# Mixture of experts after a vision model's mixer: centring and variance of a couple in quarters, two output banks, and another place for the centring

## The chip, the cores and the metric

One program on one core of a Trainium2 chip. The time is device microseconds (us) of one execution, the median of several. The engines are TensorE (PE; its weight loads PEld), VectorE (DVE), ScalarE (ACT), GpSimd (POOL) and SyncE (SP), which issues DMAs. Results of TensorE lie in eight banks `ps[:, 0..7, :]` of PSUM.

## The reference

A model in three parts: tokens from image patches, a selective scan in two directions, and a mixture of experts. Only the last is touched. With h of shape 16 x 2352 x 64:

```python
u = (h - mean(h)) / sqrt(var(h) + 1e-5)            # over the 64 channels
probs = softmax(u @ router_w.T)                    # 8 experts
rw, re = top_k(probs, 2);  rw = rw / sum(rw)
out = h + u
for e in range(8):
    y = gelu(u @ w1[e] + b1[e]) @ w2[e] + b2[e]
    out = out + combine[:, e:e+1] * y              # combine: rw at the chosen experts, else 0
```

## The kernel before

The images go in pairs: rows 0 to 63 hold the channels of one, rows 64 to 127 those of the other. A pair's 2352 tokens are 8 chunks of 294 columns (CK); two chunks are a couple, so a pair has four couples (j = 0 to 3) and the stage 32 of them. On each engine a loop over the 8 pairs holds the code of four couples; all order is written by hand, with semaphores between the engines, and each engine works in order, so that what stands behind a waiting instruction waits too.

For a couple c the main work is 8 steps: four pairs of experts for each of its two chunks. In a step, TensorE's `first` (L1266) makes two products of 64 rows x 128 columns into two banks, ScalarE's `gelu` (L1353) takes both banks (588 columns) into hid, VectorE's `scale` (L1475) multiplies them by the shares cb into hsc, and `second` (L1280) adds two products of 128 rows x 64 columns to the output bank BO, which the bias of the experts (L1276) has opened. `first` runs two steps ahead of ScalarE. After four steps `finish` (L1468) adds the residual and SyncE stores the chunk.

Between these steps later couples are prepared. In the code of couple c: `turn` (L1255) transposes the shares comb of couple c+1, VectorE's `spread` (L1462) copies them to comb_t, and SyncE writes comb_t to DRAM (comb_d, L1156), waits for that, and broadcasts it in eight DMAs into cb (L1161). Then it issues two loads of hx (L1172), chunks 2j and 2j+1 of the next pair, and, once the outputs are there, two stores (L1175). `logits` (L1246), `shift`, ten `choose` instructions and the four of `route` (L1446 to L1455) make the shares of couple c+2 on VectorE. `centre` (L1228) multiplies hx by a block matrix that removes the mean, VectorE copies the result to cen (L1394), ScalarE squares it (L1323), `variance` (L1236) averages the squares: this is couple c+3, in the middle of couple c, one chunk after the other through the one bank BV, for which ScalarE keeps the first chunk's variance aside (L1329). After the last Gelu of the couple ScalarE loads another function table (L1378), takes the exponential of the shifted logits (L1347), two logarithms (L1334, L1336) and one exponential (L1342) for the norm, and loads the Gelu table again with the next Gelu (ACT_TABLE_LOAD at L1353). From the norm GpSimd makes xn (L1200) and the residual (L1205).

Ahead of the loop three couples are prepared, one after the other (c = 0, 1, 2), and three `first` steps are made.

Of the kernel before, what the change touches and what calls it, by code (L numbers as in the profile page):

```python
# [6 lines left out]
F32 = mybir.dt.float32  # L7
# [44 lines left out]
    ("router", 128, 2 * NE), ("ew1", 128, 4 * 128), ("eb1", 128, 4), ("ew2", 128, 4 * D), ("eb2", 32, 4 * D),  # L52
# [9 lines left out]
def vit_tower(nc, x, wpack, out):  # L62
    with ExitStack() as top:
# [9 lines left out]
        comb_d = nc.dram_tensor("comb_d", (2, 4 * NE, CK), F32, kind="Internal").ap()  # L73
# [1016 lines left out]
def experts(nc, ps, sem, w, w3, h2_d, comb_d, out, v_eps):  # L1090
# [12 lines left out]
    with ExitStack() as ctx:  # L1103
        def sb(name, shape, dt=F32):
# [4 lines left out]
        comb_t = [sb(f"comb_t{k}", [4 * NE, CK]) for k in range(2)]  # L1109
        cb = [[sb(f"cb{k}_{s}", [128, 2, CK]) for s in range(STEPS)] for k in range(2)]  # L1110
        sq, osb = ([sb(f"{n}{k}", [128, CK]) for k in range(2)] for n in ("sqe", "oute"))
        var0 = sb("var0", [128, CK])
# [3 lines left out]
        comb = sb("comb", [TT, 2 * G * NE])  # L1116
# [4 lines left out]
        per_unit = dict(c_mm=1, sq=1, cen=1, v_mm=1, xn=1, res=1, h_mm=NQE, hid=NQE, scaled=NQE, l2_mm=NQE,  # L1121
                        o_done=1)
        per_couple = dict(var0=1, ln=2, rs=1, lg_mm=1, mx=1, shift=1, e=1, choose=CHOOSE, route=ROUTE,
                          tr_mm=1, comb_t=1)
# [19 lines left out]
        BV, BO, BT, BH = 0, 1, 2, 4  # L1144
# [8 lines left out]
        def _(sp):  # L1153
            def spread(cpl, b, writes):
# [3 lines left out]
                for s in range(STEPS):  # L1158
                    at = 2 * NE * (s // NQE) + 4 * (s % NQE)
                    rows = comb_d[b, at:at + 4, :].rearrange("(k im) t -> k (im t)", k=2)  # L1160
                    sp.dma_start(cb[b][s][:, :, :].rearrange("p a b -> p (a b)"),  # L1161
                                 rows.unsqueeze(0).to_broadcast([D, 2, 2 * CK])).then_inc(cb_in[b][s // NQE], 16)
# [22 lines left out]
        def _(pool):  # L1185
# [9 lines left out]
            def normalize(m, k, cpl):  # L1195
                pool.wait_ge(S["h_mm"], unit("h_mm", m - NCK, NQE))
                pool.wait_ge(S["res"], unit("res", m - NCK, 1))
                pool.wait_ge(S["cen"], unit("cen", m, 1))
# [23 lines left out]
        def _(pe):  # L1222
            def centre(m, k, loads, cpl):
                pe.wait_ge(hx_in[k // 2], 32 * loads)
                if k % 2 == 0:
                    pe.wait_ge(S["ln"], couple("ln", cpl - 1, 2))
                pe.wait_ge(S["cen"], unit("cen", m, 0))
                nc.tensor.matmul(ps[:, BV, 0:CK], w("cen"), hx[k][:, :], start=True, stop=True).then_inc(S["c_mm"], 1)  # L1228

            def variance(m, k, cpl):  # L1230
                if k % 2 == 0:
                    pe.wait_ge(S["cen"], unit("cen", m, 2))
                else:
                    pe.wait_ge(S["var0"], couple("var0", cpl, 1))
                pe.wait_ge(S["sq"], unit("sq", m, 1))
                nc.tensor.matmul(ps[:, BV, 0:CK], w("avg"), sq[k % 2][:, :], start=True, stop=True)\  # L1236
                    .then_inc(S["v_mm"], 1)

            def logits(m, k, cpl):

                pe.wait_ge(S["xn"], unit("xn", m, 2))
                pe.wait_ge(S["comb_t"], couple("comb_t", cpl - 1, 1))
                for u in range(2):
                    for t in range(NTT):
                        at = NE * (4 * t + 2 * u)
                        mm = nc.tensor.matmul(ps[0:TT, BT, at:at + 2 * NE], xn[k + u][:, TT * t:TT * t + TT],  # L1246
# [3 lines left out]
            def turn(cpl, read):  # L1250

                pe.wait_ge(S["shift"], couple("shift", read, 1))
                pe.wait_ge(S["route"], couple("route", cpl, ROUTE))
                for t in range(NTT):
                    mm = nc.tensor.transpose(ps[0:4 * NE, BT, TT * t:TT * t + TT],  # L1255
                                             comb[:, 4 * NE * t:4 * NE * t + 4 * NE], w("ident"))
                mm.then_inc(S["tr_mm"], 1)

# [11 lines left out]
            def second(n, j, s, c):  # L1270

                q, u = s % NQE, s // NQE
                if q == 0:
                    pe.wait_ge(S["o_done"], unit("o_done", n, u))
                    pe.wait_ge(S["comb_t"], couple("comb_t", c, 1))
                    nc.tensor.matmul(ps[:, BO, 0:CK], w3("eb2", 2)[:, u, :], comb_t[j % 2][:, :],  # L1276
                                     start=True, stop=False)
                pe.wait_ge(S["scaled"], unit("scaled", n, s + 1))
                for im in range(2):
                    mm = nc.tensor.matmul(ps[64 * im:64 * im + 64, BO, 0:CK], w3("ew2", 4)[:, q, :],  # L1280
# [4 lines left out]
            for c in range(3):  # L1285
                if c == 2:
                    turn(0, 0)
                if c > 0:
                    logits(2 * c - 2, 2 * c - 2, c - 1)
                for u in range(2):  # L1290
                    centre(2 * c + u, 2 * c + u, 1, c)
                for u in range(2):
                    variance(2 * c + u, 2 * c + u, c)
# [3 lines left out]
            with pe.Fori(0, PAIRS) as i:  # L1297
                for j in range(COUPLES):
                    c = i * COUPLES + j
                    n = i * NCK + 2 * j  # L1300
                    k6 = 2 * j + 6
                    for s in range(STEPS):
                        if s > 0:
                            first(n, j, s + 2)
                            second(n, j, s - 1, c)
                        if s == 0:
                            turn(c + 1, c + 1)
                        if s == 1:
                            logits(n + 4, (2 * j + 4) % NCK, c + 2)
                        if s in (2, 3):  # L1310
                            u = s - 2
                            centre(n + 6 + u, (k6 + u) % NCK, i + k6 // NCK + 1, c + 3)
                        if s in (4, 5):
                            variance(n + 2 + s, s - 4, c + 3)
# [298 lines left out]
```

## Time and profile before

| | us |
|---|---|
| median of 3 runs | 2070.78 (2068.21 to 2081.85) |
| the profiled execution | 2064.89 |
| its span | 2063.1 |
| busy over the span: PE, DVE, ACT, POOL | 1558.6, 1438.1, 1369.1, 1015.7 |
| mean granted clock of TensorE | 0.896 of full speed |

A busy time counts instructions from start to end, also where they overlap; two rows that follow each other without a wait are better read from start to start. What stands in brackets at a row's end is the time for which the engine stood before it, and who released it. A merged row, as of the two DMA issues, gives the first start and the whole time, and its x counts instructions; a product of float32 counts two. The last stage, of which this document tells, runs from 1426.9 us to the end.

### The profile page before, as it was taken

The page shows a single profiled execution, that of the slowest core. Times are in us where ns is not written, and L with a number is a line of the kernel's source. Part 1 is how long each engine was busy: PE and PEld are TensorE (multiplying, and loading weights), DVE is VectorE, ACT ScalarE, POOL GpSimd, SP SyncE. Part 2 cuts the span into 40 slices and gives each one's busy share as a digit, 9 for nine tenths or more (in the row PEclk, how much of TensorE's full clock was granted, in tenths as well). Part 3 has the DMA queues.
Part 4 walks back from the last instruction along what each step waited for, and adds up shares of the span by engine and source line. Part 5 has one row for each costly group of instructions (what it writes and reads, how often), then busy time and mean ns, then how long its engine had stood idle before and what let it go on. Part 6 is the DMA issues. An engine that isn't in the chain of part 4 may idle for free. (4 is left out here: it accounts for less than half of the span.)

```text
span 2063.1 us, 28840 instructions
## 1 busy us (share of the span) xinstructions
PE 1558.6 (76%) x7185; PEld 585.1 (28%) x7185; DVE 1438.1 (70%) x2196; ACT 1369.1 (66%) x1812; POOL 1015.7 (49%) x696
## 2 busy tenths in 40 slices
PE   6777437777777777776777777774889899889988
PEld 3333112222222222222222222222333333333433
DVE  3343128988898889888988898881466666666566
ACT  3667357776787778777877787771466656666566
POOL 2221138677877787777777877672122112221121
PEclk9999658899999899998999999896799999999999
DMA  4221169999999999999999999992445545445445
GB/s 152 78 78 58 43 152 216 242 241 243 241 245 237 242 240 247 237 247 237 246 236 249 235 246 234 249 239 76 144 150 170 174 164 174 151 164 178 156 149 172
DMA packets 131390, 393.67 MB, mean 191 GB/s; under 512 B 18657, under 2 KB 47873, under 8 KB 131073
## 3 DMA queue, kind: packets, MB, share of 16 engines
q10 hardware_dynamic: 37440, 209.28, 43.6%
q1 hardware_dynamic: 93888, 183.81, 30.0%
q14 instruction: 52, 0.42, 0.1%
q8 instruction: 10, 0.16, 0.0%
HBM read 329.26 MB, written 43.23 MB: 181 GB/s over the span
## 5 line engine op out<-in xcount | busy, mean ns | idle before, releaser
L718 POOL TENSOR_TENSOR cps<-dap,bcs 128x785 f32<-128x785 f32 x256 | 474.7, 1860 | 238.7 <-ACT dap L897 238.7
L1067 DVE TENSOR_TENSOR_SCAN ps<-dap,ps 128x786 f32<-128x786 f32 x256 | 458.9, 1793 | 55.1 <-ACT dap L894 55.0
L814 PE MATMUL ps<-chs,wsb 128*64 128x512 f32 (+1 forms) x1024 | 450.1, 568 | 60.8 <-ACT yall L962 59.3
L820 PE MATMUL ps<-cps,wdel 128*64 128x512 f32 (+1 forms) x1040 | 457.5, 569 | 2.7 <-ACT yall L962 2.7
L894 ACT ACTIVATE dap<-dts,aneg 128x786 f32<-128x786 f32 x257 | 242.8, 945 | 101.7 <-DVE dele L1077 89.7
L751 PE MATMUL ps<-stack,selbc 96*128 96x512 bf16 (+1 forms) x516 | 141.2, 357 | 223.0 <-DVE chs L1082 214.6
L1200 POOL TENSOR_TENSOR xn<-cene,rse 128x294 f32<-128x294 f32 x68 | 50.5, 763 | 509.2 <-ACT rse L1342 509.2
L897 ACT ACTIVATE dap<-dts,aneg 128x786 f32<-128x786 f32 x257 | 241.5, 940 | 58.8 <-POOL cps L718 58.8
L1353 ACT ACTIVATE hid<-ps,wsb 128x588 f32<-128x588 f32 x257 | 188.6, 746 | 136.8 <-PE ps L1266 136.3
L1047 DVE TENSOR_TENSOR ps<-ps,bcs 128x786 f32<-128x786 f32 x257 | 247.6, 963 | 37.9 <-PE ps L751 36.7
L1082 DVE TENSOR_TENSOR chs<-ps,bcs 128x785 f32<-128x785 f32 x256 | 247.7, 968 | 0.0
L1266 PE MATMUL ps<-xn,wsb 64*128 64x294 f32 x1036 | 202.6, 469 | 44.5 <-ACT hid L1353 44.5
L1475 DVE TENSOR_TENSOR hsc<-cb,hid 128x588 f32<-128x588 f32 x257 | 199.1, 775 | 41.9 <-ACT hid L1353 38.7
L814 PEld LDWEIGHTS ps<-chs,wsb 128*64 128x64 f32 x1024 | 129.4, 147 | 327.0 <-issue 234.0
L1280 PE MATMUL ps<-hsc,wsb 128*64 128x294 f32 x1024 | 186.0, 442 | 0.0
L751 PEld LDWEIGHTS ps<-stack,selbc 96*128 96x128 bf16 x516 | 32.9, 98 | 376.9 <-DVE chs L1082 300.4
L820 PEld LDWEIGHTS ps<-cps,wdel 128*64 128x64 f32 x1040 | 131.9, 147 | 7.3 <-issue 6.9
L1266 PEld LDWEIGHTS ps<-xn,wsb 64*128 64x128 f32 x1036 | 80.0, 189 | 136.2 <-ACT hid L1353 89.8
L962 ACT ACTIVATE yall<-ps 32x785 f32<-32x785 f32 x132 | 108.1, 819 | 10.5 <-PE ps L820 7.3
L166 POOL TENSOR_TENSOR xsq<-xin 96x1568 f32<-96x1568 f32 x16 | 45.4, 2857 | 133.1 <-DMA xin<-x_dram 133.1
L791 PE MATMUL ps<-xc,wsb 64*128 64x274 f32 (+1 forms) x272 | 78.5, 660 | 35.6 <-ACT bcs L945 27.1
L807 PE MATMUL ps<-fin,wsb 128*64 128x392 f32 x408 | 98.2, 615 | 9.0 <-issue 9.0
(172 smaller groups left out, 2446.2 us busy)
## 6 DMA issues: line engine op xcount, KB each, us to landing
dts<-dts_d ACTq DMA_DIRECT2D x260, 786.0 KB, 10.6
cb<-comb_d SPq DMA_DIRECT2D x264, 294.0 KB, 5.2
stack<-parts SPq DMA_DIRECT2D x204, 98.2 KB, 10.5
dts_d<-dtsb SPq DMA_DIRECT2D x17, 786.0 KB, 10.9
hx<-h_d SPq DMA_DIRECT2D x72, 147.0 KB, 4.9
h_d<-osb SPq DMA_DIRECT2D x102, 98.0 KB, 14.5
xin<-x_dram SPq DMA_DIRECT2D x16, 588.0 KB, 5.5
out_dram<-oute SPq DMA_DIRECT2D x64, 147.0 KB, 3.0
```

The lines of the kernel that those rows point to most:

```text
L718: tt(cp[t % 8][:, :], dap[k][:, 1, 0:TC], bcs[par][:, d, 1, 0:TC], ALU.mult)\
L814: return nc.tensor.matmul(ps[0:64, BY + a, 0:size], lhs, ch[t % 2][:, at:at + size], start=(t % NJ == 0), stop=(t % NJ == NJ - 1))
L820: return nc.tensor.matmul(ps[64:128, BY + a, 0:size], wdel[t // QJ % 2][:, 64 * j:64 * j + 64], cp[t % 8][:, at:at + size], start=(j == 0) ...
L894: nc.scalar.activation(dap[k][:, 0, :], dts[t % 4][:, 0, :], ACT.Exp, scale=aneg[:, t:t + 1])\
L897: nc.scalar.activation(dap[k][:, 1, :], dts[t % 4][:, 1, :], ACT.Exp, scale=aneg[:, t:t + 1])\
L1047: nc.vector.tensor_tensor(x, x, bcs[par][:, t // NJ, 0, :], ALU.mult).then_inc(T["dbx"], 1)
L1067: nc.vector.tensor_tensor_scan(x, dap[k][:, 0, :], x, 0.0, ALU.mult, ALU.add)\
L1082: nc.vector.tensor_tensor(ch[k][:, :], x[:, 0:TC], bcs[par][:, d, 1, 0:TC], ALU.mult)\
L1266: mm = nc.tensor.matmul(ps[:, BH + 2 * (s % 2) + im, 0:CK], w3("ew1", 4)[rows, q, :], xn[k][rows, :], start=True, stop=True)
L1280: mm = nc.tensor.matmul(ps[64 * im:64 * im + 64, BO, 0:CK], w3("ew2", 4)[:, q, :], scaled[s % 4][:, im, :], start=False, stop=(q == NQE - 1))
L1353: nc.scalar.activation(hid[s % 4][:, :, :], ps[:, b:b + 2, 0:CK], ACT.Gelu, bias=w("eb1")[:, q:q + 1]).then_inc(S["hid"], 1)
L1475: nc.vector.tensor_tensor(scaled[g % 4][:, :, :], cb[b][g % STEPS][:, :, :], hid[g % 4][:, :, :], ALU.mult)\
```

## The change

Centring and variance work on a couple at once. The block matrices have two 64 x 64 blocks, so each chunk's product is made in two products of 64 rows x 64 columns, four for the couple. For the second chunk the output halves are swapped (rows 0 to 63 give PSUM rows 64 to 127 and back), so that each of the four uses another quarter of the array; VectorE copies it back in two copies of 64 rows, and ScalarE squares straight from PSUM. BV now has two banks, 0 and 1, which logits (bank 0) and transposes (bank 1) share in turn, and one logarithm takes both. The output has two banks, 2 and 3, one for each chunk, and both are opened by a pair of bias products of 32 rows, for which the shares are transposed to 64 rows (comb_t, comb_d have 64 rows instead of 32).

The places change as well. `centre` is now of couple c+4 and stands at the end of couple c, behind the last `second` and ahead of the bias. `turn` comes after step 2, `logits` after step 3, `variance` (of c+3) after step 5. VectorE's `spread` comes after its third product, `shift` after the fourth; `finish` of the second chunk and the three copies come ahead of `route` and of the next couple's first product. SyncE's order is as before. Core of the diff:

```diff
-            def centre(m, k, loads, cpl):
-                pe.wait_ge(hx_in[k // 2], 32 * loads)
-                if k % 2 == 0:
-                    pe.wait_ge(S["ln"], couple("ln", cpl - 1, 2))
-                pe.wait_ge(S["cen"], unit("cen", m, 0))
-                nc.tensor.matmul(ps[:, BV, 0:CK], w("cen"), hx[k][:, :], start=True, stop=True).then_inc(S["c_mm"], 1)
+            def centre(j, loads, cpl):
+                pe.wait_ge(hx_in[j], 32 * loads)
+                pe.wait_ge(S["ln"], couple("ln", cpl - 1, 1))
+                pe.sem_inc(S["v_free"], 1)
+                for a in range(2):
+                    for u in range(2):
+                        mm = nc.tensor.matmul(ps[halves((a + u) % 2), BV + u, 0:CK], w("cen")[halves(a), halves(a)],
+                                              hx[2 * j + u][halves(a), :], start=True, stop=True)
+                mm.then_inc(S["c_mm"], 1)
...
+            def bias(n, b, cpl):
+                pe.wait_ge(S["comb_t"], couple("comb_t", cpl, 1))
+                pe.wait_ge(S["o_done"], unit("o_done", n, 0))
+                for u in range(2):
+                    rows = slice(32 * u, 32 * u + 32)
+                    nc.tensor.matmul(ps[:, BO + u, 0:CK], w("eb2")[rows, :], comb_t[b][rows, :],
+                                     start=True, stop=False)
...
-                    for s in range(STEPS):
-                        if s > 0:
-                            first(n, j, s + 2)
-                            second(n, j, s - 1, c)
-                        if s == 0:
-                            turn(c + 1, c + 1)
-                        if s == 1:
+                    for s in range(1, STEPS):
+                        first(n, j, s + 2)
+                        second(n, s - 1)
+                        if s == 2:
+                            turn(c + 1)
+                        if s == 3:
                             logits(n + 4, (2 * j + 4) % NCK, c + 2)
-                        if s in (2, 3):
-                            u = s - 2
-                            centre(n + 6 + u, (k6 + u) % NCK, i + k6 // NCK + 1, c + 3)
-                        if s in (4, 5):
-                            variance(n + 2 + s, s - 4, c + 3)
+                        if s == 5:
+                            variance(c + 3)
+                    second(n, STEPS - 1)
+                    centre(j, i + 2, c + 4)
+                    bias(n + 2, (j + 1) % 2, c + 1)
                     first(n, j, STEPS + 2)
-                    second(n, j, STEPS - 1, c)
...
+            def squares(cpl):
+                for u in range(2):
+                    act.wait_ge(S["v_mm"], couple("v_mm", cpl - 1, 1))
+                    act.wait_ge(S["cen"], couple("cen", cpl, (1, 3)[u]))
+                    nc.scalar.activation(sq[u][:, :], ps[:, BV + u, 0:CK], ACT.Square).then_inc(S["sq"], 1)
...
+            def keep_centred(cpl, par):
+                dve.wait_ge(S["xn"], unit("xn", cpl * 2 - 4, 2))
+                dve.wait_ge(S["c_mm"], couple("c_mm", cpl, 1))
+                v.tensor_copy(cen[2 * par][:, :], ps[:, BV, 0:CK]).then_inc(S["cen"], 1)
+                for a in range(2):
+                    v.tensor_copy(cen[2 * par + 1][64 * a:64 * a + 64, :], ps[64 - 64 * a:128 - 64 * a, BV + 1, 0:CK])\
+                        .then_inc(S["cen"], 1)
...
+                        if g == 3:
                             spread(c + 1, (j + 1) % 2, i * 2 + ((j + 1) // 2 + 1))
-                        if g == 1:
+                        if g == 4:
                             shift(c + 2)
...
+                    finish(n + 1, 2 * j + 1, i * COUPLES + (j + 1))
+                    keep_centred(c + 4, j % 2)
                     route(c + 2)
                     scale(n, STEPS, (j + 1) % 2, i * 2 + ((j + 1) // 2 + 1))
-                    finish(n + 1, 2 * j + 1, i * COUPLES + (j + 1))
```

TensorE, first couple of the loop, the place of the centring in the kernel before. hx6 and hx7 are chunks 6 and 7, xn the normed chunks, hsc the scaled hidden values:

```order
L1246 MATMUL ps<-wsb,xn5 98x16 x3
L1263 REGISTER_ALU
L1266 MATMUL ps<-xn1,wsb 128x294 x2
L1280 MATMUL ps<-hsc1,wsb 64x294 x2
L1224 ISA
L1226 ISA
L1228 MATMUL ps<-hx6,wsb 128x294
L1263 REGISTER_ALU
L1266 MATMUL ps<-xn1,wsb 128x294 x2
L1280 MATMUL ps<-hsc2,wsb 64x294 x2
L1227 REGISTER_ALU
L1228 MATMUL ps<-hx7,wsb 128x294
```

And the end of the same couple after the change (L1230 is the centring, L1274 the bias, L1284 `first`, L1293 `second`):

```order
L1293 MATMUL ps<-hsc2,wsb 64x294 x2
L1293 MATMUL ps<-hsc3,wsb 64x294 x2
L1225 ISA
L1226 REGISTER_ALU
L1230 MATMUL ps<-hx0,wsb 64x294
L1230 MATMUL ps<-hx1,wsb 64x294
L1230 MATMUL ps<-hx0,wsb 64x294
L1230 MATMUL ps<-hx1,wsb 64x294
L1271 REGISTER_ALU
L1274 MATMUL ps<-comb_t1,wsb 128x294 x2
L1281 REGISTER_ALU
L1284 MATMUL ps<-xn2,wsb 128x294 x2
```

The centring moved from the middle to the end of the couple, and it reads chunks 0 and 1 where it read 6 and 7.

SyncE, the same couple after the change; the order is the same as before, where the line numbers are two higher and comb_t has 32 rows:

```order
L1154 DMA comb_d<-comb_t1 64x294
L1155 ISA
L1159 DMA cb1_0<-comb_d 128x1x588
L1159 DMA cb1_1<-comb_d 128x1x588
L1159 DMA cb1_2<-comb_d 128x1x588
L1159 DMA cb1_3<-comb_d 128x1x588
L1159 DMA cb1_4<-comb_d 128x1x588
L1159 DMA cb1_5<-comb_d 128x1x588
L1159 DMA cb1_6<-comb_d 128x1x588
L1159 DMA cb1_7<-comb_d 128x1x588
L1169 ISA
L1170 ISA
```

```order
L1170 DMA hx0<-h2_d 128x294
L1169 REGISTER_ALU
L1170 ISA
L1170 DMA hx1<-h2_d 128x294
L1173 ISA
L1173 DMA out_dram<-oute0 128x294
```

Nothing moved here: the loads of hx0 and hx1 are issued in the couple at whose end TensorE now centres them.

VectorE at the end of a couple before (r_num to comb are the routing, hsc0 the next couple's first product, oute1 the output of the second chunk):

```order
L1446 TENSOR_TENSOR r_num<-r_both,r_e 98x96
L1447 REGISTER_ALU
L1448 TENSOR_REDUCE r1_den<-r_num 98x12
L1449 REGISTER_ALU
L1450 RECIPROCAL r1_rden<-r1_den 98x12
L1452 REGISTER_ALU
L1455 TENSOR_TENSOR comb<-r_num,r1_rden 98x6x2x8
L1473 REGISTER_ALU
L1474 REGISTER_ALU
L1475 TENSOR_TENSOR hsc0<-cb0_0,hid0 128x588
L1467 ISA
L1468 TENSOR_TENSOR oute1<-ps,res3 128x294
```

and after:

```order
L1470 TENSOR_TENSOR oute1<-ps,res3 128x294
L1391 ISA
L1392 REGISTER_ALU
L1393 COPY cene2<-ps 128x294
L1395 COPY cene3<-ps 64x294 x2
L1446 REGISTER_ALU
L1448 TENSOR_TENSOR r_num<-r_both,r_e 98x96
L1449 REGISTER_ALU
L1450 TENSOR_REDUCE r1_den<-r_num 98x12
L1451 REGISTER_ALU
L1452 RECIPROCAL r1_rden<-r1_den 98x12
L1454 REGISTER_ALU
```

The output and the copies of the centred couple now stand ahead of the routing, and with it ahead of the next couple's first product.

## Rows read from the trace of the kernel before

**Rows 1.** Stretches: length; busy (count) PE, PEld, DVE, ACT, POOL; PEclk, DMA, GB/s.
```profile
1792.72:1810.52 17.80, 16.45 (x93) 7.08 (x91) 11.84 (x30) 11.36 (x18) 3.54 (x4) 1.00 0.51 177
...
1766.00:1770.00 4.00, 4.00 (x16) 1.35 (x12) 2.06 (x5) 1.20 (x2) 0.00 (x0) 0.57 0.52 174
```
**Rows 2.** Chain that ended last, one couple: start us, us, what.
```profile
1797.16 0.76 ACT hid L1353
...
1797.96 0.77 PE ps L1266 x4
...
1810.52 1.28 ACT L1378
```
**Rows 3.** Timeline of TensorE, one couple: start us, us, line, operation [idle before].
```profile
1797.96 0.77 PE L1266 MATMUL ps<-xn,wsb 64*128 64x294 f32 x4 [1.35 <-ACT hid L1353]
1798.65 0.72 PE L1280 MATMUL ps<-hsc,wsb 128*64 128x294 f32 x4
1799.30 0.43 PE L1255 MATMUL ps<-wsb,comb 98*32 98x98 f32 x3
...
1800.36 0.76 PE L1276 MATMUL ps<-comb_t,wsb 32*128 32x294 f32 x2
...
1804.17 0.76 PE L1228 MATMUL ps<-hx,wsb 128*128 128x294 f32 x2
1804.87 0.77 PE L1266 MATMUL ps<-xn,wsb 64*128 64x294 f32 x4
...
1808.24 0.76 PE L1236 MATMUL ps<-sqe,wsb 128*128 128x294 f32 x2
```
**Rows 4.** Chain that ended last, whole span: table visits of the passes' first couples.
```profile
1478.67 1.28 ACT L1378
...
1627.80 1.28 ACT L1378
...
1700.56 1.28 ACT L1378
...
1999.49 1.28 ACT L1378
```
**Rows 5.** Timeline of all engines at a turn of the loop over pairs.
```profile
1763.97 0.45 DVE L1462 COPY comb_t<-ps 32x294 f32<-32x294 f32 x1 [2.84 <-PE ps L1280]
...
1764.57 1.18 PE L1246 MATMUL ps<-wsb,xn 128*98 128x16 f32 x12 [1.56 <-DVE comb_t L1462]
...
1767.64 1.35 PE L1228 MATMUL ps<-hx,wsb 128*128 128x294 f32 x2
```
**Rows 6.** Timeline of VectorE, the couple of rows 3.
```profile
1799.86 0.45 DVE L1462 COPY comb_t<-ps 32x294 f32<-32x294 f32 x1
...
1804.97 0.46 DVE L1394 COPY cene<-ps 128x294 f32<-128x294 f32 x1 [0.64 <-PE ps L1228]
1805.35 0.76 DVE L1475 TENSOR_TENSOR hsc<-cb,hid 128x588 f32<-128x588 f32 x1
...
1813.43 0.25 DVE L1446 TENSOR_TENSOR r_num<-r_both,r_e 98x96 f32<-98x96 f32 x1
...
1814.26 0.38 DVE L1455 TENSOR_TENSOR comb<-r_num,r_rden 98x96 f32<-98x96 f32 x1
```
**Rows 7.** Timeline of SyncE's queue, the same couple.
```profile
1807.39 0.98 SPq L1172 DMA_DIRECT2D hx<-h_d x2
```
**Rows 8.** The tile hx from 1500 to 1980, its 52 loads of L1172.
```profile
DMA to landing us min/median/max: 4.6/4.9/6.3
```
**Rows 9.** Timeline of all engines ahead of the loop.
```profile
1437.19 2.18 PE L1246 MATMUL ps<-wsb,xn 128*98 128x16 f32 x12 [3.02 <-POOL xn L1200]
...
1451.77 2.18 PE L1246 MATMUL ps<-wsb,xn 128*98 128x16 f32 x12 [2.18 <-POOL xn L1200]
...
1465.96 1.39 ACT L1353 ACTIVATE hid<-ps,wsb 128x588 f32<-128x588 f32 x2
```
**Rows 10.** Line L1165, the eight loads of hx ahead of the loop.
```profile
DMA to landing us min/median/max: 2.1/2.8/3.3
```

## What I expect, and why

> **What bounds the kernel now.** The change is confined to the last stage, the experts, which starts with the first centring product at 1426.9 us and ends with the span at 2063.1. The first view is the table by stretches: in one couple (two chunks of 294 columns) of 17.80 us TensorE shows 16.45 us of work, VectorE 11.84, ScalarE 11.36, GpSimd 3.54 [rows 1]. So TensorE comes first, but it is not the whole bound. The chain of waits names the loop that repeats [rows 2]: ScalarE loads the logarithm table (at 1792.72, where the stretch of [rows 1] begins), does its four small instructions, loads the Gelu table, and its first Gelu starts at 1797.16; from 1797.96 TensorE is the chain without a break until a product of L1266 ends 0.8 us before the next visit at 1810.52, near 1809.7; in between ScalarE does one Gelu. Read TensorE's rows beside it: it waits only once in a couple, 1.35 us [rows 3]. The loop is therefore about 6 us of ScalarE's table visit plus 11.8 us of TensorE. Of these 11.8 us, every row of TensorE between 1797.96 and 1809.7 counts.
>
> Seven times, at the turns of the loop over pairs, more is paid. Seven passes of four couples take 1999.49 - 1478.67 = 520.82 us, 74.40 each, against 4 x 17.80 = 71.20, so a turn costs 3.2 us [rows 4]. VectorE does not start its copy comb_t for 2.84 us after its last instruction, TensorE stands 1.56 us for it, and then the granted clock is 0.57 of full speed in 1766 to 1770, that is mostly at 1.2 instead of 2.4 GHz [rows 5, 1].
>
> **The change, part by part.** Step 1, TensorE's work. Centring and variance were four products of a couple, each 0.69 us from start to start (1804.17 to 1804.87), the bias two; all have rows of 0.76 us [rows 3]. They become two sets of four quarters and one pair. Two products in different row halves (L1266, 64 rows x 128) already take 0.69 us together, two in different column halves (L1280) 0.65 [rows 3]; no row shows quarters in both directions. The lower bound is that four take the 0.69 of a pair, the upper that they go two by two, 1.38. I take 0.69, as both kinds of pair overlap. TensorE's work falls by 3 x 0.69 to 16.45 - 2.07 = 14.38 us.
>
> Step 2, the chain as it stands. Centring, bias and the couple's last pair of L1280 go behind all its other products, that is into the time of the table visit. Out of the 11.8 us go two centrings 1.38, one variance 0.69 (the other lay behind already), a bias 0.69 and one pair of L1280 0.65: 3.4 us. ScalarE's two logarithms become one of twice the columns and its copy of the variance goes, for which I count nothing; the two squares move behind the second Gelu. VectorE gets a third copy. Taken alone this would give about 14.4 us for a couple.
>
> Step 3, what is late next: the load of hx. SyncE's order is unchanged: write comb, wait for it, eight broadcasts into cb, two loads of hx, two stores. In before, the couple whose hx is loaded here is centred in the middle of the following couple: loaded from 1807.39 on and landed some 5 us later, it is read by the centring at 1804.17 + 17.80 = 1821.97, 9 us later [rows 3, 7, 8]. Now the same two loads, of chunks 2j and 2j+1, are read by the centring at the end of the same couple. There is no load in advance any more. And the load comes after comb_t, which the change moves from the start of the couple to behind the fourth product of VectorE. This closes a new loop through the queue:
> from the start of the copy comb_t, 1799.86, to the issue of the second load, in the middle of the two issues' 0.98 us, 1807.39 + 0.49 = 1807.88: 8.02 us [rows 6, 7];
> from issue to landing, median 4.9 us: 4.90 [rows 8];
> hand-over 0.05, and centring until VectorE's copy starts, 1804.17 to 1804.97: 0.85 [rows 3, 6];
> three copies, one of which takes 0.38 to 0.40 until the next instruction starts: 1.20; the routing's four instructions, which the change leaves behind the copies, 1813.43 to 1814.26 + 0.38: 1.21 [rows 6];
> the first product of VectorE 0.76 and its hand-over: 0.81;
> on TensorE a pair of L1280 0.65, of L1266 0.69, of L1280 0.65, the transposes 0.43 and their hand-over 0.10: 2.52 [rows 3]; then comb_t of the next couple.
> The sum is 8.02 + 4.90 + 0.85 + 1.20 + 1.21 + 0.81 + 2.52 = 19.51 us. This loop is longer than the 17.80 of now, and the gain of step 2 cannot show. A couple becomes slower by 1.7 us. TensorE waits for hx with the bias and the next pair of L1266 queued behind the centring; VectorE waits with the routing and the product behind it, and ScalarE, after two Gelus, for L1266.
>
> Step 4, the clock. With 14.4 us of work in 19.5, TensorE stands 5.1 us, most of it in one piece of 3.5 to 4 us before the centring. At a turn, waits of 1.35 and 1.56 us close together were followed by a stretch in which a centring took 1.35 instead of 0.76 us [rows 3, 5]. Of the seven passes one took 72.76 us, the other six (520.82 - 72.76) / 6 = 74.7 [rows 4]: I read this as six turns with such a stretch and one without. I expect such a stretch in nearly every couple. If it covers the centring alone, the loop gets 1.35 - 0.76 = 0.6 us; the bias and L1266 behind it are waiting for VectorE anyway. If it covers the 2.5 us of products before comb_t too, it is up to 2.4 us more. I take 0.6: 20.1 us.
>
> Step 5, the ends. Before the loop, the three couples are prepared one after the other: logits start at 1437.19 and at 1451.77, the first Gelu at 1465.96 [rows 9]. In the new order the second logits wait for one centring, the ten choosing instructions (each about the length of one of the routing's four), a routing and the transposes, some 8.5 us instead of 14.6; from them to the Gelu there lie logits 2.2, shift 0.6, variance 1.4, logarithm and exponentials 1.7, table 1.3, with their hand-overs about 8 instead of 14.2. With a microsecond of margin that is 11 us less, once. At the turn of the loop VectorE's 2.84 us now lie between its products for steps 0 and 1, which have 0.7 us of slack against TensorE: 2.1 us instead of 3.2, seven times, -8 us.
>
> The sum: the profiled execution took 2064.89 us (span 2063.1). 31 intervals x (20.1 - 17.8) = +71, -11, -8: 2117. The median of the runs shown is 5.9 us above the profiled one; with two thirds of this I say 2121 us.
>
> **A rule against step 1.** The quarters (rows 0 to 63, columns 0 to 63) and (rows 64 to 127, columns 64 to 127) of one chunk write the same bank; the pairs of L1266 write two banks [rows 3], so no row decides. The Trainium skill, TensorEngine Tiling (Array Packing), Gotcha 1: PSUM Pressure, says that different row tiles cannot access one PSUM bank at the same time. By it the four quarters would go two by two, 1.38 us.
>
> **The rivals.** *Quarters in two turns.* For it: the pair that shares a bank is new. Then centring costs 0.65 to 0.69 us more on the loop of step 3, 20.8 us: 2121 + 31 x 0.69 = 2142. The Trainium skill's rule above would give this.
>
> *Heavier clock.* The slow stretch also covers products ahead of comb_t: 2 us more, 22.1: 2121 + 62 = 2183. Against it: TensorE is nearly continuously busy from the centring on, and at the turn shown the slow stretch ended within 1766 to 1770, with TensorE busy [rows 1].
>
> *The load is in time, the other sign.* If hx landed before TensorE is through with the last pair of L1280, TensorE's own work and one wait would set the couple: from that pair to the first pair of the next couple lie 0.72 + 0.80 + 1.20 + 1.21 + 0.81 = 4.7 us over VectorE, in which TensorE has 3.4 us of work, so 14.38 + 1.3 = 15.7 us, and 2064.9 - 31 x 2.1 - 19 = 1981. The price is in one number, issue to landing. For the loop to be back at 17.8 it has to be 3.2 us, and with the 19 us of step 5 the kernel is even at 18.4, that is at 3.8 us. For it: the eight loads at the start of the stage landed after 2.1 to 3.3 us [rows 10]. Against it: these had no broadcasts before them; behind the eight broadcasts the fastest of 52 took 4.6 us, and the order stays [rows 8].
>
> *No change.* A load that comes half in time, with the gains at the ends, gives 2055 to 2085.
>
> **How the numbers follow.** Chances: the load's loop with quarters at once and a mild clock 0.55; quarters in two turns, or a clock between, 0.20; the heavy clock 0.11; no change 0.07; faster 0.07. The likeliest gives 2121. Its lower edge is landing after 4.6 us with full clock, 19.2: 2064.9 + 43 - 19 = 2089, and I go to 2086; above, I go to 2180 for two turns with some of the heavy clock. Within 1% (about what a measurement of this kernel can tell from no change) is 2050 to 2091: chance 0.08, faster 0.07, slower 0.85.
>
> **What would show it.** Right: a wait of TensorE for the DMA of hx in front of each centring, some 3 to 4 us; a couple of 19.5 to 21 us between table visits; the second load issued about 8 us after comb_t; VectorE's first product some 5 us after its Gelu; TensorE's busy time down by 2 us a couple. Four quarters of 0.7 us together prove step 1, 1.35 at full clock the rule. The first Gelu near 1455 us proves step 5. Wrong: no wait for hx and couples near 15.7 us, or a landing below 3.8 us.

## The result, and the profile after

| us | before | after |
|---|---|---|
| median (four runs each) | 2074.36 (2068.21 to 2081.85) | 2183.14 (2178.51 to 2186.11) |
| the profiled execution | 2064.89 | 2184.88 |
| its span | 2063.1 | 2183.1 |
| mean granted clock of TensorE | 0.896 | 0.843 |

The kernel before has one run more here than in the table ahead. The change makes the kernel slower: ratio 1.0526, 95% interval 1.0494 to 1.0557. That is 3 us above the top of my range (2180) and 62 above the number I gave (2121).

First the table by stretches, of one couple after, from one load of the logarithm table to the next; then the ten microseconds around its centring; then most of the stage. Columns as in [rows 1].

```profile
1785.11:1807.70 22.59, 17.43 (x103) 7.38 (x99) 11.86 (x31) 10.75 (x15) 2.99 (x4) 0.77 0.42 138
1791.50:1801.50 10.00, 7.56 (x30) 3.11 (x32) 5.11 (x11) 2.60 (x5) 0.00 (x0) 0.50 0.21 76
1480.00:2180.00 700.00, 535.61 (x3061) 229.48 (x3061) 369.40 (x924) 332.75 (x462) 89.84 (x120) 0.80 0.42 137
```

The kernel before shows for most of its stage:

```profile
1480.00:2060.00 580.00, 524.86 (x2845) 224.74 (x2843) 370.77 (x910) 356.65 (x533) 109.89 (x124) 0.98 0.49 164
```

The couple of the first row took 22.59 us where [rows 1] had 17.80. A granted clock of 0.50 is the level of 1.2 GHz; the mean of 0.80 over 700 us means that 40% of the time was spent there, against 4% before. TensorE's busy time of 17.43 us is therefore not comparable with the 16.45 of [rows 1]: part of it is the same work at half speed.

The chain of waits after, one round of it (L1464 is VectorE's copy comb_t, L1284 `first`, L1293 `second`, L1265 the transposes, L1274 the bias):

```profile
1779.90 0.47 DVE comb_t L1464
...
1780.39 2.08 DMA comb_d<-comb_t
...
1782.49 0.53 SPq L1159
...
1787.86 0.52 SPq L1170
...
1788.62 5.08 DMA hx<-h_d
1793.70 0.23 issue
1793.94 1.25 PE ps L1230 x8
1795.19 1.28 PE ps L1274 x4
1796.47 2.26 PE ps L1284 x8
1798.73 1.18 PE ps L1293 x4
1799.91 1.28 PE ps L1284 x4
1801.19 0.89 PE ps L1293 x4
1802.08 0.39 PE ps L1265 x3
...
1802.56 0.47 DVE comb_t L1464
```

Before, the chain went ScalarE's table visit, then TensorE [rows 2]. Now no table visit is in it. It goes from the copy comb_t through the write, the eight broadcasts' issues (L1159), the two loads' issues (L1170), the landing of hx, the centring (L1230) and TensorE's products to the next comb_t, 22.66 us later. The timeline of TensorE shows the same couple, beside [rows 3]:

```profile
1784.87 0.72 PE L1242 MATMUL ps<-sqe,wsb 64*64 64x294 f32 x8
...
1787.56 1.21 PE L1293 MATMUL ps<-hsc,wsb 128*64 128x294 f32 x8
1793.94 1.25 PE L1230 MATMUL ps<-hx,wsb 64*64 64x294 f32 x8 [5.17 <-DMA hx<-h_d]
1795.12 1.35 PE L1274 MATMUL ps<-comb_t,wsb 32*128 32x294 f32 x4
...
1798.66 1.25 PE L1293 MATMUL ps<-hsc,wsb 128*64 128x294 f32 x4
```

TensorE waits 5.17 us for hx in this couple. Of the 31 couples from one comb_t to the next, 27 have such a wait of 3.8 to 6.5 us; in the other four it is 1.1 to 1.5 us, and the centring then runs at full clock. And the first and last table visits, before and after (columns: shortest, median, longest in ns; first and last start):

```profile
L1378 ACT ACT_TABLE_LOAD  x32: 1283/1283/1283, 1478.7 to 2052.9; - x32
```

```profile
L1377 ACT ACT_TABLE_LOAD  x32: 1283/1283/1283, 1467.3 to 2169.5; - x32
```

The first visit came 11.4 us earlier (1478.7 to 1467.3), although the stage's first centring product came 1.3 us later (1428.24 instead of 1426.89). The 31 intervals grew from (2052.9 - 1478.7) / 31 = 18.52 to (2169.5 - 1467.3) / 31 = 22.65 us, +128 in all. The rest, +3.4, lies behind the last visit. The sum is +120, the difference of the two spans.

### The profile page after: what moved, and what is told of

Read it like the earlier page. It is cut to its first block and busy times, and to the rows that moved or that the text cites. A ratio compares the mean times of both kernels' runs of the same rounds, so it can differ in the third digit from the quotient of the medians.

```text
span 2183.1 us, 29244 instructions
## 1 busy us (share of the span) xinstructions
PE 1568.7 (72%) x7477; PEld 589.0 (27%) x7477; DVE 1447.0 (66%) x2235; ACT 1347.9 (62%) x1742; POOL 997.1 (46%) x696
## 5 line engine op out<-in xcount | busy, mean ns | idle before, releaser
L1067 DVE TENSOR_TENSOR_SCAN ps<-dap,ps 128x786 f32<-128x786 f32 x256 | 458.6, 1792 | 54.7 <-ACT dap L894 54.6
L1284 PE MATMUL ps<-xn,wsb 64*128 64x294 f32 x1036 | 237.5, 556 | 0.0
L1293 PE MATMUL ps<-hsc,wsb 128*64 128x294 f32 x1024 | 200.2, 484 | 13.7 <-DVE hsc L1477 13.7
L1477 DVE TENSOR_TENSOR hsc<-cb,hid 128x588 f32<-128x588 f32 x257 | 189.9, 765 | 25.2 <-issue 18.3
L1230 PE MATMUL ps<-hx,wsb 64*64 64x294 f32 x288 | 43.1, 685 | 165.3 <-DMA hx<-h_d 162.4
L1393 DVE COPY cene<-ps 128x294 f32<-128x294 f32 x36 | 16.7, 465 | 188.8 <-PE ps L1230 188.8
L1336 ACT ACTIVATE sqe<-ps 128x294 f32<-128x294 f32 x70 | 29.0, 416 | 170.6 <-DVE cene L1393 151.2
L1284 PEld LDWEIGHTS ps<-xn,wsb 64*128 64x128 f32 x1036 | 101.4, 230 | 110.6 <-issue 60.4
```

The lines of the kernel that those rows point to most:

```text
L1067: nc.vector.tensor_tensor_scan(x, dap[k][:, 0, :], x, 0.0, ALU.mult, ALU.add)\
L1284: mm = nc.tensor.matmul(ps[:, BH + 2 * (s % 2) + im, 0:CK], w3("ew1", 4)[rows, q, :], xn[k][rows, :], start=True, stop=True)
L1293: mm = nc.tensor.matmul(ps[64 * im:64 * im + 64, BO + u, 0:CK], w3("ew2", 4)[:, q, :], scaled[s % 4][:, im, :], start=False, stop=(q == NQ ...
L1477: nc.vector.tensor_tensor(scaled[g % 4][:, :, :], cb[b][g % STEPS][:, :, :], hid[g % 4][:, :, :], ALU.mult)\
```

## The experiments

Three theories about the wait and the loss. A (mine): the loads of hx are issued behind comb_t's write and eight broadcasts and read in the same couple, which closes a loop longer than the old couple; everything slow follows from that. B: something else in the change is dear (the quarters, the place of the centring), or the low clock is a thing of its own. C: VectorE's copies and routing ahead of the next couple's first product bound the new order by themselves. A second question was why it was 62 us more than I gave: the loop or the clock. The table below is worked out from each profile's table visits and granted clock, as means over the 31 intervals; its last column leaves out the intervals with a turn of the loop or with low clock. It serves all the experiments.

```
                      mean interval of   of it at   an interval without
                      two visits, us     1.2 GHz    low clock and turn
before                18.52               0.8       17.80
after                 22.65               9.3       one, 16.9, behind one of 27.6
loads first           17.28               3.1       15.5
loads half            19.13               5.1       15.5 to 17.8
six extra products    22.60               5.7       18.6 to 21.2
three extra products  22.35               7.1       -
routing ahead         16.19               2.4       14.5 to 14.9
whole products        17.43               2.5       15.8
two pairs a turn      15.13               0.7       14.5 to 14.9
four pairs a turn     15.00               0.6       14.5 to 14.9
before, two pairs     18.20               0.6       17.80
```

**The loads first.** SyncE issues the two loads of hx ahead of comb_t's write and the broadcasts, in the kernel after (e1) and in the kernel before (e2).

```diff
                 for j in range(COUPLES):
-                    spread(p * COUPLES + (j + 1), (j + 1) % 2, ...)
                     for c in (2 * j, 2 * j + 1):
                         sp.wait_ge(S["res"], unit("res", p * NCK + c, 1))
                         sp.dma_start(hx[c][:, :], ...).then_inc(hx_in[c // 2], 16)
+                    spread(p * COUPLES + (j + 1), (j + 1) % 2, ...)
```

> The changed kernel with one thing moved: SyncE issues the two loads of hx ahead of the write of comb_t and the eight broadcasts. Theory A (the load of hx, queued behind comb_t and the broadcasts, closes the loop): the 5 us wait in front of the centring goes, the slow clock goes with it, couples of 15.5 to 16.3 us instead of 22.7, total 1980 to 2010 us. Theory B (the quarters or something else in TensorE's new order lower the clock by themselves): the wait for hx goes, but the products keep 1.2 GHz for much of a couple and the couple stays above 18 us, total above 2080. Theory C (VectorE's copies and routing ahead of the next couple's first product bound the new order by themselves): no wait for hx, full clock, couples of 17.5 us or more, total 2040 to 2070.

> The kernel before with the same move of the two loads ahead of comb_t and the broadcasts. Theory A: there the load had about 9 us to spare, so nothing changes, ratio 0.997 to 1.003 to the kernel before. A rival, that the order of the loads is worth something by itself (less load on the queue when the outputs are stored, or broadcasts that come 1 us later and hold up VectorE), gives a change of over 0.5% either way.

Measured: e1 2014.31 us, ratio to before 0.9731 (0.9693 to 0.9769); e2 2071.54, ratio 0.9995 (0.9970 to 1.0021). One line, moved, turns the change from 5.3% slower to 2.7% faster; the same move is worth nothing in the kernel before, where a load had 9 us to spare. A stands: all of the loss hangs on the place of these loads. B falls, since a couple at full clock takes 15.5 us with the quarters and the new places as they were. e1 lies 4 us above the 1980 to 2010 expected: the couples without low clock came as expected, but the seven with a turn of the loop took 19.3 to 23.4 us. The profile of e1, its table by stretches and TensorE's timeline:

```profile
1774.28:1789.76 15.48, 14.12 (x103) 6.17 (x99) 11.94 (x31) 10.50 (x16) 3.00 (x4) 1.00 0.65 207
```

```profile
1793.35 0.73 PE L1230 MATMUL ps<-hx,wsb 64*64 64x294 f32 x8
1794.08 0.77 PE L1274 MATMUL ps<-comb_t,wsb 32*128 32x294 f32 x4
1794.78 1.33 PE L1284 MATMUL ps<-xn,wsb 64*128 64x294 f32 x8
1797.50 0.72 PE L1293 MATMUL ps<-hsc,wsb 128*64 128x294 f32 x4 [1.39 <-DVE hsc L1477]
```

TensorE has 14.12 us of work at full clock (I had 14.38), no wait for hx, and one wait of 1.39 us for VectorE, which does the copies and the routing before the next product. Of C this much is left, and it does not make the kernel slower. That is my rival of the load in time: 15.7 us a couple was worked out, 15.48 came at full clock. Its total of 1981 us did not: the turns and the low clock behind them make the mean interval 17.28 us.

**The loads half way** (e4): issued between the fourth and the fifth broadcast.

```diff
                 for s in range(STEPS):
+                    if s == NQE and load:
+                        load()
...
```

> The changed kernel with the two loads of hx issued between the fourth and the fifth broadcast. They are issued 2.6 us earlier and have four broadcasts less before them. Theory A: the loop through the queue gets 2.6 to 3.5 us shorter, couples of 19.2 to 20.1 us if the clock stays low after the wait, total 2075 to 2105 us; if the wait gets short enough to keep the clock, 17.5 to 18 us and 2030 to 2045. Theories B and C give no change.

Measured, one run: 2074.58, even with before and at the lower edge of A's 2075 to 2105. SyncE's timeline:

```profile
1579.21 0.50 SPq L1154 DMA_DIRECT2D comb_d<-comb_t  x1
1581.26 2.48 SPq L1161 DMA_DIRECT2D cb<-comb_d  x4
1583.99 0.98 SPq L1172 DMA_DIRECT2D hx<-h_d  x2
```

The landing of the tile hx, in e4 and after:

```profile
DMA to landing us min/median/max: 3.7/4.4/5.9
```

```profile
DMA to landing us min/median/max: 4.3/5.1/6.4
```

Four broadcasts fewer ahead of the loads take 2.5 us of issues off the loop, and the landing is 0.7 us shorter than after. The part from comb_t to the centring falls from 14.2 to 11.4 us on average, the part from the centring to the next comb_t from 8.5 to 7.8. The sum of both, 3.5 us in each of 31 couples, is the 109 us between the two times, as A says.

**Is it the clock?** Extra products ahead of the wait for hx keep TensorE busy; they write a bank that the centring then overwrites, so they add work and change no value. Six (e3), then three (e5).

```diff
-            def centre(j, loads, cpl):
-                pe.wait_ge(hx_in[j], 32 * loads)
+            def centre(j, loads, cpl, warm=0):
                 pe.wait_ge(S["ln"], couple("ln", cpl - 1, 1))
+                for _ in range(warm):
+                    nc.tensor.matmul(ps[:, BV, 0:CK], w("cen"), w("ew1")[:, 0:CK], start=True, stop=True)
+                pe.wait_ge(hx_in[j], 32 * loads)
```

> The changed kernel with six products more in front of each centring in the loop (128 x 128 with the centring's weights over 294 columns of another weight, into the centring's own bank, which the centring then overwrites): 4.1 us of work at full clock in the time in which TensorE waits for hx. The order of all else stays. If the slow clock after the wait costs what its rows say (centring to transposes 8.3 us at 1.2 GHz, about 5.6 at 2.4, and VectorE's 3.9 us then lies over part of it), the couple falls from 22.7 to 20.0 to 20.6 us, total 2110 to 2125. If the clock is without weight, the time stays at 2183 or grows a little.

> The changed kernel with three extra products ahead of the wait for hx in front of each centring of the loop: 2.1 us at full clock and 3.8 us at the low one, so that they never outlast the wait of about 5 us (six of them outlasted it where the clock was low). Theory A, the length of the low stretches follows from how long TensorE stands: they shorten from 9.25 us in a couple to 4 to 7, and a couple falls from 22.65 to 20.5 to 22 us, total 2115 to 2165. A rival, that half an occupied gap does not matter to the clock: total within 1% of 2183.

Neither gained what a shorter low stretch was to give: 2181.77 and 2183.76 (one run each), no better than after. But e3's rows separate the two parts of the question. Its timeline of TensorE:

```profile
1784.03 3.24 PE L1227 MATMUL ps<-wsb 128*128 128x294 f32 x12
1788.87 0.72 PE L1232 MATMUL ps<-hx,wsb 64*64 64x294 f32 x8 [1.60 <-DMA hx<-h_d]
...
1792.98 1.25 PE L1295 MATMUL ps<-hsc,wsb 128*64 128x294 f32 x4 [0.85 <-DVE hsc L1479]
...
1806.73 1.21 PE L1244 MATMUL ps<-sqe,wsb 64*64 64x294 f32 x8
...
1811.05 3.24 PE L1227 MATMUL ps<-wsb 128*128 128x294 f32 x12
1814.22 0.72 PE L1232 MATMUL ps<-hx,wsb 64*64 64x294 f32 x8
```

and a stretch of it, columns as in [rows 1]:

```profile
1792.00:1806.00 14.00, 13.15 (x51) 5.91 (x51) 7.32 (x17) 3.51 (x6) 0.00 (x0) 0.50 0.35 102
```

The centring is back at full clock (0.72 us for the four quarters). Where the clock stayed full, the part from the centring to comb_t took 6.6 to 6.7 us, close to the 6.54 of my step 3, and the couple 18.6 to 21.2. But the low stretch was not gone, it came later: all of 1792 to 1806, in which TensorE was busy for 13.15 us, has the clock at 0.50. A couple with 12 us or more of it took 26 to 28 us: the slow products made TensorE itself the bound, hx had long landed (no wait at 1814.22), and the extra products then stood on the path. On average e3 won 0.6 us from the centring to comb_t (7.84 instead of 8.47) and lost 0.6 on the way to the centring (14.77 instead of 14.19). With three products a wait of 2.3 to 4.6 us was left in 28 of 31 couples; the centring ran wholly at 1.2 GHz in 11 of the loop's 32 couples, where after it did in 28, but here too the low stretch then mostly began behind it, and the part from the centring to comb_t kept 8.25 of 8.47 us. So filling the gap gained nothing, though the slow products behind it do cost time; most of the low clock went with the wait itself (e1: 3.1 us a couple, e6: 2.4, most of it in the seven couples with a turn).

**The routing ahead** (e6): e1, and VectorE does `route` before `finish` and the copies, which takes 1.2 us off the path behind TensorE's last product.

```diff
+                    route(c + 2)
                     finish(n + 1, 2 * j + 1, i * COUPLES + (j + 1))
                     keep_centred(c + 4, j % 2)
-                    route(c + 2)
```

> Loads first (as e1_loads_first) and, on VectorE, the routing ahead of the second chunk's output and of the copies of the centred couple instead of behind them. With the loads in time, TensorE stands 1.35 to 1.39 us in each couple in front of the first pair of L1293, for VectorE's product that comes behind output, copies and routing. The routing can run while VectorE waits for the last pair of the couple. If VectorE's tail is what is left of the wait, the couple at full clock falls from 15.49 us to 14.7 to 15.0 and the wait to 0.6 us or less, and with fewer gaps the low clock gets rarer: total 1965 to 1995 us against 2014. If the wait has another cause, the couple stays at 15.5 and the total at 2005 to 2020.

Measured: 1982.48, ratio 0.9575 (0.9544 to 0.9607), as expected. The wait is down to 0.49 us, so the wait of 1.39 us was VectorE's tail:

```profile
1737.73 0.72 PE L1293 MATMUL ps<-hsc,wsb 128*64 128x294 f32 x4 [0.49 <-DVE hsc L1477]
```

**Whole products** (e7): e1 with the 128 x 128 centring and variance of before, one per chunk, and two copies instead of three. It asks what the quarters are worth.

```diff
-                for a in range(2):
-                    for u in range(2):
-                        mm = nc.tensor.matmul(ps[halves((a + u) % 2), BV + u, 0:CK], w("cen")[halves(a), halves(a)],
-                                              hx[2 * j + u][halves(a), :], start=True, stop=True)
+                for u in range(2):
+                    mm = nc.tensor.matmul(ps[:, BV + u, 0:CK], w("cen"), hx[2 * j + u][:, :], start=True, stop=True)
...
```

> Loads first (as e1_loads_first) with centring and variance as whole products of 128 x 128, one for each chunk into a bank of its own, and one copy for each chunk instead of three in all: the quarters undone, all places kept. If the quarters of a couple take the 0.7 us that their rows show, this adds 1.4 us of TensorE to a couple and takes 0.5 us of VectorE: couple at full clock 16.3 to 16.7 us instead of 15.49, total 2035 to 2055. If it is VectorE's tail alone that counts, the shorter copies make it faster: 15.1 us, total near 2000.

Measured: 2022.76 (2021.33 to 2023.28), ratio 0.9759 (0.9734 to 0.9784). Its interval overlaps e1's, so the two totals are not apart, and it stands below the 2035 to 2055 expected. A couple at full clock, and its centring on TensorE:

```profile
1700.00:1715.80 15.80, 15.04 (x93) 7.16 (x91) 11.32 (x29) 10.68 (x16) 3.00 (x4) 1.00 0.58 171
```

```profile
1701.24 1.26 PE L1229 MATMUL ps<-hx,wsb 128*128 128x294 f32 x4
1702.42 0.76 PE L1270 MATMUL ps<-comb_t,wsb 32*128 32x294 f32 x4
```

Two whole products one behind the other take 1.18 us from start to start, four quarters 0.65 to 0.72. So TensorE has 0.9 us more work than in e1, not the 1.4 expected, and the couple is only 0.3 longer (16.3 to 16.7 were expected): most of it fills the time in which TensorE stood for VectorE. The gain with the loads in time (17.80 to 15.8 us) thus comes from what e7 keeps of the change, the new places, two output banks and one logarithm, which were not tried apart; the quarters' part is small in e1's order. What they are worth with the routing ahead was not tried.

**The turns** (e8: e6 with the code of two pairs in the loop on all five engines; e9: four pairs; e10: two pairs in the kernel before).

```diff
-            with dve.Fori(0, PAIRS) as i:
-                for j in range(COUPLES):
+            with dve.Fori(0, PAIRS // 2) as i2:
+                for i in (i2 * 2, i2 * 2 + 1):
+                  for j in range(COUPLES):
...
```

> As e6_route_ahead, and on all five engines the loop's code holds two pairs instead of one, so that it turns 4 times instead of 8. In e1_loads_first a couple with a turn of the loop took 19.3 to 23.4 us against 15.5, with the low clock for up to 13.7 us in it. If the cost is that of the jump back (VectorE's 2.8 to 3.9 us before its next instruction, and the low clock behind it), four turns less save 4 x 4 to 6 us, 15 to 25 us against e6_route_ahead. If it is code that is fetched anyway as it comes, the gaps stay at eight and nothing is saved.

> As e8_two_pairs_a_turn, but four pairs in the loop's code, so two turns in all. In e8 the three couples with a turn took 20.5 to 20.8 us against 14.5, in e6_route_ahead the seven took 20.0 to 21.8. If the cost of a turn does not grow with the length of the code, two turns less save about 12 us: 1936 to 1946 us. If longer code costs more at a turn, or stalls inside the loop's body, it is 1950 or more.

> The kernel before with two pairs in the loop's code, nothing else. There a turn costs 3.2 us on average, 1.56 of it a wait and the rest the slow clock. Four turns less save 4 x 3.2 = 13 us, 0.6%: total 2058 to 2063, and the couples stay at 17.8 us. A rival, that a turn costs the same 6 us as in e8_two_pairs_a_turn, gives 2048.

Measured: e8 1952.98, ratio 0.9422 (0.9391 to 0.9453); e9 1949.38, 0.9392 (0.9342 to 0.9441), not apart from e8; e10 2059.33, 0.9939 (0.9910 to 0.9967). Four turns fewer were worth 1982.5 - 1953.0 = 29.5 us, 7.4 each, more than the 15 to 25 expected. In e8 the three couples with a turn took 20.5 to 20.8 us against 14.5, so a turn that is left costs 6.0 to 6.3 us. A turn that is left in e8, first VectorE, then TensorE:

```profile
1709.15 1.45 DVE L1481 TENSOR_TENSOR hsc<-cb,hid 128x588 f32<-128x588 f32 x2 [3.12 <-issue]
```

```profile
1709.25 1.35 PE L1286 MATMUL ps<-xn,wsb 64*128 64x294 f32 x4 [3.93 <-issue]
1710.53 1.25 PE L1295 MATMUL ps<-hsc,wsb 128*64 128x294 f32 x4
```

Both engines stand 3 to 4 us for nothing that the profile shows, and TensorE comes back at 1.2 GHz. The Trainium skill, Runtime: NRT & Kernel Launch, Instruction fetch mechanics, says that a taken branch breaks the sequential fetch of instructions, and that the engine stalls until the target is fetched where it lies outside the window already held. The rows agree with such a stall at each turn; what fills it was not tested.

Four pairs a turn (e9) were to save 12 us more; its median is 3.6 us below e8's. Between the first and the last visit its profile has 464.9 us, e8's 469.0. Its one turn took 24.3 us where e8's three took 20.5 to 20.8, and two couples inside the code, without a turn, took 17.0 and 17.2 us, with low clock in both. So both signs of the expected rival are there, a dearer turn and a stall within the longer code; why, stays open. In the kernel before the same saving is small, 10.5 us for four turns (2069.78 to 2059.33 in one measurement), near the 13 expected, since a turn there cost 3.2 us [rows 4].

**The write of 64 rows** (e11): the kernel before with comb_t and comb_d of 64 rows, of which nobody reads the upper 32.

> The kernel before with comb_t and comb_d of 64 rows instead of 32 (the upper 32 zero and read by nobody). It isolates one term of the loop through the queue: the write of comb landed 1.5 us after its issue with 32 rows and 2.0 with 64 in the changed kernel. If the rows are the cause, it is 2.0 here too, and the total stays at 2066 to 2080, as nothing waits for the broadcasts that long. If the cause is other traffic of the changed kernel, it stays at 1.5.

Measured, one run: 2067.80, even. The write's issues, from e10 (32 rows) and e11 (64 rows) (columns: count, KB each, median us to landing):

```profile
comb_d<-comb_t SPq DMA_DIRECT2D x26, 36.8 KB, 1.6
```

```profile
comb_d<-comb_t SPq DMA_DIRECT2D x26, 73.5 KB, 2.0
```

The rows alone make the write land 0.4 us later. After shows the same 2.0 us.

## Why the prediction was right in direction and short in size

Two terms of the sum failed: in step 3 the way of the load through the queue, too short by 1.2 us a couple, and in step 4 the low clock, too cheap by 0.9 us. Together they are 65 of the 68 us by which the profiled execution was missed.

- **Step 1, the quarters: right.** The variance's four quarters took 0.72 us together (L1242 at 1784.87), one turn, at full clock, and 0.65 from start to start; TensorE's work in e1 is 14.12 us against 14.38 worked out. At 1.2 GHz they took 1.25. The Trainium skill's Gotcha 1 (TensorEngine Tiling (Array Packing), PSUM Pressure), by which quarters in one bank would go two by two in 1.38 us, is not borne out for quarters that write different rows of the bank; that rival falls.
- **Step 2, what the change would give alone: too low for the change's own order.** With the loads in time it gives 15.5 us a couple, not "about 14.4", since VectorE's copies and routing hold up the next pair of `second` for 1.39 us; the rival *load in time* had this. The 14.5 us of e6 and e8 need the routing ahead, which the change does not have.
- **Step 3, the new loop through the queue: the mechanism is right, and its first half was sized 1.2 us too short. This is the larger miss.** From comb_t to the centring I had 8.02 + 4.90 + 0.05 = 12.97 us; the mean of 31 couples is 14.19. In the couple shown it is 14.04, and its terms say where: to the middle of the two issues 8.57 instead of 8.02, of which the write of 64 rows is 0.5 (2.0 us instead of 1.5; I kept the old one, e11 shows the cause), and from there to the centring 5.47 instead of 4.95, of which the hand-over from landing to TensorE is 0.23 instead of 0.05 and the rest a later landing. TensorE's wait became 5.17 us, where I had 3.5 to 4. From the centring to the next comb_t I had 6.54, and where the clock was full 6.6 to 6.7 came (e3, e4, and two couples of after).
- **Step 4, the clock: failed in size too.** I took 0.6 us, low clock for the centring alone. In the 24 couples without a turn the second half took 7.99 us, not 7.14. The rows L1230 to L1293 of the timeline and the stretch 1791.50 to 1801.50 show why: the low clock (0.50) covers the centring, the bias, the first products and the products before comb_t. My argument that bias and L1284 wait for VectorE anyway held nearly: VectorE's product was ready at 1798.52, and L1293 started at 1798.66. It did not hold for the products of L1293, L1284 and L1293 that follow: they took 3.35 us until the transposes, where I had 1.99 [rows 3]. This was written down as the rival *heavier clock*, 22.1 us a couple and 2183 us in all, to which I gave 0.11; its size is what came (22.18 without a turn). Its 2 us over mine were put down to the clock alone, though, and more than half of them (1.2) came from the queue of step 3, so that the rival's total of 2183 agrees with the measured 2183 by luck. I had argued against it from one turn, where TensorE was busy again at once and the low stretch ended within 4 us [rows 1]; after a wait of 5 us in nearly every couple that row was no measure.
- **Step 5, the ends: right.** The first visit came 11.4 us earlier, for 11 predicted; counted from the stage's first product, the preparation is 12.7 us shorter. A turn adds 10.11 - 7.99 = 2.1 us to the second half, as predicted.
- **The sum.** Per couple 20.1 was given and 14.19 + 7.99 = 22.18 came: 1.2 from the queue, 0.9 from the clock, 2.1 x 31 = 65 us. With 3.4 us behind the last visit this is the 68 us between the 2117 of the sum and the 2184.9 of the profiled execution. Of the 68, 62 show in the median, since I had added 4 us for it and it lies 1.7 us below the profiled execution. Where I chose the nearest row for each term, I took it from a kernel in which the load had slack and the write half its rows, and a few tenths add up 31 times. The range's top of 2180 left out the rival's own 2183.
- **The rivals** *load in time* and *no change* did not come by themselves. With the loads first a couple at full clock took 15.48 (15.7 worked out), but the kernel 2014 us instead of 1981, as its turns were much dearer than 2.1 us; with the loads half way the kernel was even, as priced.

## What to carry to other kernels

When a consumer is moved earlier, look up where its load is issued: a load that is issued in the same round as it is read, behind work of that round, closes a loop through the queue, and no gain elsewhere shows until its issue moves too. Here the place of two loads in SyncE's order was worth 8% (ratio 1.053 against 0.973), and with routing ahead of the copies and two pairs in a turn the same change gives 0.942, the best kernel of these beside the one with four pairs. Price a wait on TensorE as the wait plus slower products behind it up to the next link of the loop, and ask of each term that is taken from the old kernel what the change does to it: here the write of comb_t had twice the rows.

## What the runs showed of the chip that I had not expected

- Low clock outlasts the wait that it comes with: TensorE stood 5.17 us until 1793.94, and the granted clock was 0.50 for the ten microseconds from 1791.50 to 1801.50, in 7.56 of which it worked. In e3 it was 0.50 for all of 14 us (1792 to 1806) with 13.15 us of work in them, after a gap of 4.84 us of which 3.24 had been filled.
- Four products of 64 x 64 in four quarters of the array, two and two into one bank but into different rows of it, take the time of one pair, 0.72 us; two products of 128 x 128 took 1.26 (e7).
- A DMA write of 64 rows of 1176 bytes lands 0.4 to 0.5 us later than one of 32.
- A turn of the loop over pairs took 6.0 to 6.3 us in e8 (3.9 us of TensorE standing still in the one shown, and a low clock behind it), and four turns fewer saved 7.4 each against e6; in the kernel before a turn costs 3.2 us. With four pairs in the code the one turn took 9.8 us more than another couple (24.3 against 14.5).
